# Sorted feed-forward: fourteen shared tiles first, the last batch's routing between them, other routing steps in other slots

### What does this kernel compute?

```python
x = x + attention(layernorm(x))      # 1 head, scores over 1024 x 1024, softmax, row norm at the end
x = x + ffn(layernorm(x))
x = x + state_space(layernorm(x))    # projection, causal convolution of 4 taps, scan, gate, norm, projection
x = x + ffn(layernorm(x))

def ffn(x):                          # swiglu(h) = silu(h[:128]) * h[128:]
    shared = swiglu(x @ sw1 + sb1) @ sw2 + sb2
    probs = softmax(x @ gate_w + gate_b)                 # 8 experts
    p, idx = top_k(probs, 2)
    return shared + sum over the two: p * (swiglu(x @ rw1[idx] + rb1[idx]) @ rw2[idx] + rb2[idx])
```

### Which lines change?

`stream` puts fourteen shared tiles first instead of six. PE starts `experts` as soon as the stage is over, and the steps of `rows_of_last` are laid between the tiles, at given tile numbers n; the y tiles get one PSUM bank instead of two, so that a bank is free for the routing. The zero fill of the tails is issued once the tile map is known, and the wait for the scattered rows stands behind it. In attention and in the state-space block the steps of `r_chain`, of the logits, the turns and the ranks, and GpSimd's scatters move to other t. Behind the first feed-forward `combined` of batches 1 and 2 comes later. In the fence "..." marks parts left out.

```diff
 
         def stream():
 
-            order = [("s", g) for g in range(6)]
-            r, g = 0, 6
+            order = [("s", g) for g in range(NG - 2)]
+            r, g = 0, NG - 2
             while r < NR_T:
...
             what, i = stream()[n]
             return k * NQ + n, what, (k * NR_T + i if what == "r" else i), i
+
+        def bank_h(k, q, j):
+
+            return ((2, 3, 4, 5), (2, 4, 5, 6))[k][2 * (q % 2) + j]
+
+        BANK_Y = (6, 7)
 
         def routed_until(k, n):
...
 
             def tails_cleared(k):
                 sp_.wait_ge(s["r_mp"], k + 1)
-                for par in range(2):
-                    sp_.wait_ge(s["r_sc%d" % par], 16 * 2 * T * (k + 1) * B // 2)
                 for e in range(NE):
                     first = sp_.value_load(runi[0:1, e:e + 1], min_val=0, max_val=NE * REG - GT)
                     sp_.dma_start(xs_dram[bass.ds(first, GT)].rearrange("(p j) c -> p (j c)", j=G4),
                                   zeros[:]).then_inc(s["r_zf"], 16)
                 sp_.wait_ge(s["r_zf"], 16 * NE * (k + 1))
+                for par in range(2):
+                    sp_.wait_ge(s["r_sc%d" % par], 16 * 2 * T * (k + 1) * B // 2)
 
             def rows_for(k, n):
...
             def experts(k):
                 for n in range(NQ):
+                    if n == 6:
+                        rows_shared(routed(k, B - 2))
                     if stream()[n] == ("r", 0):
+                        rows_shared(routed(k, B - 1))
                         tails_cleared(k)
                     rows_for(k, n)
                 all_scattered(k)
 
-            for b in range(B):
+            for b in range(B - 2):
                 rows_shared(routed(0, b))
             sp_.wait_ge(s["a_x"], 2 * B)
...
                 pool.tensor_tensor(nrm[:, 4, h], nrm[:, 3, h], half[:, h], ALU.pow).then_inc(s["a_pw"], 1)
 
             def attend(b, last):
+                if b >= 3:
+                    r_scatter(routed(0, b - 3), 5, T)
                 if b >= 1:
                     r_power(routed(0, b - 1))
                 if not last:
                     rows_power(b + 1, "a")
                 if b >= 2:
-                    r_scatter(routed(0, b - 2), 0, 3)
+                    r_scatter(routed(0, b - 2), 0, 2)
                 norm_power(b, 0)
                 if b >= 2:
-                    r_scatter(routed(0, b - 2), 3, T)
+                    r_scatter(routed(0, b - 2), 2, 5)
                 norm_power(b, 1)
 
             rows_power(0, "a")
             for b in range(B):
                 attend(b, b == B - 1)
+            r_scatter(routed(0, B - 3), 5, T)
...
                 last = isinstance(b, int) and b == B - 1
                 for t in range(T):
                     n = b * T + t
-                    if b >= 3 and t < 4:
-                        r_scatter(routed(1, b - 3), 4 + t, 5 + t)
+                    if t == 2 and b >= 1:
+                        r_power(routed(1, b - 1))
+                    if b >= 3 and t < 3:
+                        r_scatter(routed(1, b - 3), 4 + t, 5 + t if t < 2 else T)
                     if 0 < t < T - 1:
                         carried(b, t, par)
                     if t > 0:
                         root(n - 1, (t - 1) % T)
                     if not (last and t == T - 1):
                         scaled_rows(*follow(b, t, par))
-                    if t == 2 and b >= 1:
-                        r_power(routed(1, b - 1))
-                    if t >= 6 and b >= 2:
-                        r_scatter(routed(1, b - 2), 2 * (t - 6), 2 * (t - 5))
+                    if t >= 4 and b >= 2:
+                        r_scatter(routed(1, b - 2), t - 4, t - 3)
                     if t in (5, 6) and not (isinstance(b, int) and b >= B - 2):
                         rows_power(b + 2, t - 5)
...
                     rows_power(b, hf)
             scaled_rows(0, 0, 0)
             batches(pool, sequence)
+            r_scatter(routed(1, B - 3), 4, T)
             r_power(routed(1, B - 1))
-            r_scatter(routed(1, B - 3), 4, T)
...
                 for n in range(NQ):
+                    rows_of_last(k, n)
                     if n + 2 < NQ:
                         e_rows(k, n + 2)
                     if n + 1 < NQ:
...
                         exps(b, t + 1)
-                    if p and t == 0:
-                        r_turned(p, 2, 7)
-                    if p and t == 2:
-                        r_exp(p)
...
                     if t == T - 2 and not last:
                         rows_hi(b + 1, "a")
                         rows_full(b + 1, "a")
+                    if p and t == 1:
+                        r_exp(p)
                     if r and t in (3, 4):
                         r_norm(r, 4 * (t - 3), 4 * (t - 2))
+                    if r and t == T - 1:
+                        r_turned(r, 2, 7)
                 if not last:
                     queries(b + 1)
                     values(b + 1)
...
-            def rows_of_last(k, bank):
-                r = routed(k, B - 1)
-                r_turned(routed(k, B - 2), 2, bank)
-                r_exp(routed(k, B - 2))
-                r_norm(r, 0, T)
-                for h in range(3):
-                    r_turned(r, h, bank)
-                r_exp(r)
-
-            rows_of_last(0, 7)
+            def rows_of_last(k, n):
+                r, bank = routed(k, B - 1), (7, 3)[k]
+                if n == 1:
+                    r_exp(routed(k, B - 2))
+                if n in (3, 4):
+                    r_norm(r, 4 * (n - 3), 4 * (n - 2))
+                if n in (5, 6, 7):
+                    r_turned(r, n - 5, bank)
+                if n == 9:
+                    r_exp(r)
+
             experts(0)
 
...
                     channels(b, t)
-                    if p and t == 0:
-                        r_turned(p, 2, 3)
-                    if r and t in (6, 7):
-                        r_turned(r, t - 6, 3)
+                    if r and t in (5, 6, 7):
+                        r_turned(r, t - 5, 3)
                     if t == 0 and not last:
                         rows_both(b + 1, 0, 1 - par)
                     if more and c == 2:
                         conv_silu(nb, nh, 0)
                     if t == 1 and not last:
                         softplus_exp(b + 1)
+                    if p and t == 1:
+                        r_exp(p)
                     if t == 4 and not last:
                         decays(b + 1, 1 - par)
-                    if p and t == 4:
-                        r_exp(p)
                     if t == 5 and not last:
                         decay_rows(b + 1)
                     if not (last and t == T - 1):
...
 
-            def rows_of_last(k, bank):
-                r = routed(k, B - 1)
-                r_logits(routed(k, B - 2), 2, bank)
-                r_ranks(routed(k, B - 2), bank)
-                for h in range(3):
-                    r_turn(r, h, bank)
-                    r_logits(r, h, bank)
-                r_ranks(r, bank)
+            def rows_of_last(k, n):
+                r, bank = routed(k, B - 1), (7, 3)[k]
+                if n == 2:
+                    r_ranks(routed(k, B - 2), bank)
+                if n in (5, 6, 7):
+                    r_logits(r, n - 5, bank)
+                if n in (4, 5, 6):
+                    r_turn(r, n - 4, bank)
+                if n == 9:
+                    r_ranks(r, bank)
 
             def e_rows(k, n):
                 q, what, i, own = tile(k, n)
...
-                reached(pe, s["r_db"], q - 1)
+                reached(pe, s["r_db"], q)
                 for j in range(G4):
                     c = slice(j * P, (j + 1) * P)
-                    m = pe.matmul(PS[:, 6 + q % 2, c], gat[:, q % 2, c], w[:, 2 * F:2 * F + D], start=True, stop=True)
+                    m = pe.matmul(PS[:, BANK_Y[k], c], gat[:, q % 2, c], w[:, 2 * F:2 * F + D], start=True, stop=True)
                 m.then_inc(s["r_dy"], 1)
 
             def experts(k):
-                pe.wait_ge(s["r_ps"], (k + 1) * B)
+                pe.wait_ge(s["a_x"], 2 * B) if k == 0 else pe.wait_ge(s["m_x"], NT)
                 e_rows(k, 0)
                 e_rows(k, 1)
                 e_hidden(k, 0)
                         e_rows(k, n + 2)
                     if n + 1 < NQ:
                         e_hidden(k, n + 1)
+                    rows_of_last(k, n)
                     e_output(k, n)
 
             pe.wait_ge(s["ld_s"], 16 * N_S)
...
                         rows_t(b + 1)
-                    if p and t == 0:
-                        r_logits(p, 2, 7)
-                    if p and t == 2:
+                    if p and t == 3:
                         r_ranks(p, 7)
...
                 if not last:
                     queries(b + 1)
                 weigh(b, T - 1)
...
-            rows_of_last(0, 7)
             experts(0)
 
-            pe.wait_ge(s["r_ya"], 2)
+            pe.wait_ge(s["r_ya"], 1)
 
             def rows_t2(b, hf):
...
```

(58 more changed lines are left out.)

### Where does the old version spend its time?

How to read it: one execution, slowest core, us unless ns; L and a number is a source line. 1 busy time by engine, 2 the same in 40 slices (tenths; PEclk the granted TensorE clock), 3 DMA queues, 4 the chain that set the end, 5 groups by cost and what they waited for, 6 DMA issues and landing times. The chain is left out here.

```text
span 1689.0 us, 24173 instructions
## 1 busy us (share of the span) xinstructions
PE 1214.8 (72%) x6780; PEld 975.8 (58%) x6780; DVE 976.9 (58%) x3134; ACT 710.1 (42%) x1621; POOL 870.6 (52%) x1000
## 2 busy tenths in 40 slices
PE   3998778887259987338988788787888525998620
PEld 2887777777236654227777667576776513665410
DVE  4667676765526554155877675766666533664314
ACT  3554545554126654234554444343443212655420
POOL 1014334443436777713554666565757463677760
PEclk9999999999579999659999888897888757999965
DMA  7001000110246655121110202021110034665518
GB/s 160 23 1 35 30 24 31 39 40 35 86 134 185 178 162 150 40 99 51 76 76 1 106 9 109 13 79 52 39 73 20 27 101 142 175 190 150 148 55 278
DMA packets 79895, 144.47 MB, mean 86 GB/s; under 512 B 16882, under 2 KB 37929, under 8 KB 76692
## 3 DMA queue, kind: packets, MB, share of 16 engines
q1 hardware_dynamic: 56236, 105.61, 20.0%
q0 software_dynamic: 18176, 34.14, 6.0%
q10 hardware_dynamic: 5352, 3.17, 1.0%
HBM read 91.45 MB, written 57.42 MB: 88 GB/s over the span
## 5 line engine op out<-in xcount | busy, mean ns | idle before, releaser
L462 POOL DMA_INDIRECT expert_rows<-AF,ids x312 | 309.4, 992 | 156.2 <-ACT AF L636 83.0
L450 POOL DMA_INDIRECT sorted_rows<-xrow,pos x256 | 267.7, 1046 | 109.9 <-issue 78.8
L636 ACT ACTIVATE AF<-AF,shr 128x128 f32<-128x128 f32 x312 | 99.4, 390 | 138.5 <-DMA expert_rows<-AF,ids 137.3
L957 PE MATMUL PS<-AF 128*128 128x512 f32 x312 | 154.4, 619 | 3.6 <-ACT AF L617 3.6
L1159 PE MATMUL PS<-wt,AF 128*128 128x256 f32 x512 | 151.0, 448 | 0.1
L1058 PE MATMUL PS<-AF 128*128 128x128 f32 x1024 | 134.1, 287 | 0.5 <-DVE AF L1624 0.5
L967 PEld LDWEIGHTS PS<-AF 128*128 128x128 f32 x624 | 84.2, 201 | 86.1 <-DVE AF L1448 64.0
L1058 PEld LDWEIGHTS PS<-AF 128*128 128x128 f32 x1024 | 130.4, 204 | 4.6 <-issue 2.3
L1159 PEld LDWEIGHTS PS<-wt,AF 128*128 128x128 f32 x512 | 112.5, 231 | 18.6 <-issue 1.0
L967 PE MATMUL PS<-AF 128*128 128x128 f32 x624 | 89.8, 290 | 39.4 <-DVE AF L1448 39.4
L944 PE MATMUL PS<-mk,AF 128*128 128x128 f32 x440 | 72.1, 291 | 57.5 <-DMA AF<-sorted_rows 48.1
(11 more groups left out here) (282 smaller groups left out, 3016.8 us busy)
## 6 DMA issues: line engine op xcount, KB each, us to landing
AF<-sorted_rows SPq DMA_DIRECT2D x110, 264.0 KB, 3.3
AF<-expert_weights SPq DMA_DIRECT2D x78, 257.0 KB, 2.8
ycb<-expert_rows SPq DMA_DIRECT2D x16, 1024.0 KB, 6.8
AF<-decay_rows SPq DMA_DIRECT2D x8, 2048.0 KB, 7.1
sorted_rows<-xrow SPq DMA_DIRECT2D x16, 528.0 KB, 2.8
expert_rows<-AF,ids POOLq DMA_INDIRECT x312
sorted_rows<-zeros SPq DMA_DIRECT2D x16, 264.0 KB, 2.2
X<-in_L_attn_a_Q_dram SPq DMA_DIRECT2D x8, 512.0 KB, 4.3
```

What stands on the lines that cost most here:

```text
L450: pool.indirect_dma_start(xs_dram, bass.IndirectOffsetOnAxis(ap=pos[:, par, t, n:n + 1], axis=0), xrow[:, par, t, :], None).then_inc(s["r_ ...
L462: pool.indirect_dma_start(y_dram, bass.IndirectOffsetOnAxis(ap=ids[:, i % 6, j:j + 1], axis=0), ybuf[:, i % 3, j * P:(j + 1) * P], None, b ...
L636: act.activation(ybuf[:, i % 3, c], yb1[:, q % 2, c], ACT.Copy, scale=shr[:, i % 6, j:j + 1]).then_inc(s["r_do"], 1)
L957: pe.matmul(PS[:, 2 + 2 * (q % 2) + j, :], w[:, j * F:(j + 1) * F], xTs[:, q % 2, :], start=True, stop=True).then_inc(s["r_dh"], 1)
```

### What were the times without the change?

| | before |
|---|---|
| median of 3 runs | 1696.92 us (1688.48 to 1703.99) |
| the profiled execution's own time | 1690.91 us |
| its span | 1689.0 us |
| PE busy | 1214.8 us (72%) |
| VectorE (DVE) busy | 976.9 us (58%) |
| GpSimd (POOL) busy | 870.6 us (52%) |
| ScalarE (ACT) busy | 710.1 us (42%) |
| attention | to about 427 us |
| first feed-forward: first and last GpSimd issue | 514.94 us, about 716 us |
| state-space block | about 733 to 1343 us |
| second feed-forward: first GpSimd issue | 1440.00 us |

### Did it help?

The edit saved 2.9% of the run time.

The changed kernel takes 1644.7 us (median of 4 runs, 1641.8 to 1653.06) against 1694.38 us for the kernel before (4 runs, 1688.48 to 1703.99; a fourth was added to the three of the table above): a ratio of 0.971, 95% interval 0.965 to 0.977. The profiled execution took 1641.8 us, with a span of 1640.0 us against 1689.0 us.

A forecast was written before the change was run, and what follows sets the result against it. The prediction took PE, working through one queue in order, to be stopped by routing in attention and the state-space block. Its terms, 30 + 35 + 5 - 8 + 5 = 67 us off 1697, gave about 1630 us, between 1595 and 1675.

The forecast's parts named there:

- The ranks' wait in attention goes, about 30 us.: Attention: with the chain in step 0 and ranks in step 3, nearly all 33 us of PE's wait goes, about 30 us.
- The turn's wait in the state-space block goes, 35 of 41 us, and the spread scatters give 5 us more.: State-space block: chain ends before PE's turn, saving 35 of 41 us; spread scatters save 5, half PE's wait for GpSimd's sums.
- The gap from the last scatter to the first routed result shrinks from 32 to about 20 us, by the early zero fill.: Between a stage and its routed tiles: zero fill ahead of the scatters' end shrinks the 32 us gap to about 20.
- The late chains cost 8 us in the first feed-forward and nothing in the second.: Feed-forward starts: chains between shared tiles delay batch 6's scatters about 15 us, batch 7's about 20; 8 us lost, first only.
- The fourteen shared tiles save nothing themselves.: Feed-forward: no saving from the fourteen shared tiles, because GpSimd's four issues a routed tile set the pace as before.
- Starting the next norm after one combined batch gives 5 us.: Behind the first feed-forward: starting the norm after one combined batch saves 5 us.
- the sum of 67 us off: Whole kernel: 30 + 35 + 5 - 8 + 5 = 67 us off 1697, about 1630 us.
- The rival that gave 1720 us: Whole kernel: low PE clock, routed tiles 30 us later per feed-forward, waits only exchanged; about 1720 us; chance of slower 0.03.

### Why was the prediction near, and which step missed?

The kernel went from 1694 to 1645 us, and the main cause is that PE no longer stands at routing steps whose input VectorE has not finished. In attention PE stood 33.3 us at the ranks, in six waits of up to 5.6 us for VectorE's chain, and the stage is now 30.5 us shorter; with those steps put back alone the kernel took 1675.0 us, the stage was 29.5 us longer again, and the wait came back (33.3 us). In the state-space block PE stood 41.0 us at the turn that needed VectorE's place list. With the routing steps and GpSimd's scatters at their old places the block took 588.1 us, with the scatters alone put back 548.8 us, so the steps' slots are worth 39 us there; 588.1 us is 5 us more than the kernel before took, and why stays open. The whole block gained 33.8 us, from 582.7 to 548.9 us: 20.4 us of PE's idle time, and 13.4 us of its busy time for the same matmuls, at a mean granted clock of 0.91 against 0.87. The two starts of the feed-forward took 23 us back.

A routing matmul without its input held up the stage's own matmuls behind it: PE was idle for up to 5.6 us at one of them. The Trainium skill says in "PSUM — Partial Sum Buffer", section "Engine vs sequencer instructions", that matmuls start and complete in program order. The traces agree.

The steps of the prediction, each with what was measured:

- *The ranks' wait in attention goes, about 30 us.* Right: the wait went and the stage ended 30.5 us earlier.
- *The turn's wait in the state-space block goes, 35 of 41 us, and the spread scatters give 5 us more.* The first half was right in that the wait went and the block became shorter; the sum was 40 us and the block gained 33.8 us. The second half failed. PE's wait for GpSimd's sums did not shrink by half, it grew from 10.3 to 44.6 us. The 5 us for the scatters did not show either: with them put back alone the kernel took 1647.4 us, and the block 548.8 against 548.9 us, where traces of the same code differ by up to 5 us. In the trace a row norm's power and four scatters of the routing stand ahead of the sum at step 2. With the old scatter places the wait is still 34.8 us, and with the routing steps back as well, but the power at its new place, it is 15.4 us, so neither of the two explains it alone, and about 19 us of it came with the steps' new slots. What moving the power alone does was not tried.
- *The gap from the last scatter to the first routed result shrinks from 32 to about 20 us, by the early zero fill.* Right: 19.7 us; with the fill put back behind the wait for the scatters it was 32.2 us and the kernel took 1668.8 us.
- *The late chains cost 8 us in the first feed-forward and nothing in the second.* This step failed. They cost 18.1 and 5.1 us, with the 12 us of the early zero fill already taken off. The prediction had batch 6's scatters 15 us late, which was right (16.3 us, counted from the stage's end), but batch 7's only 20 us late: their first is 34.0 us later, their last 30.5 us (87.5 us after the stage's end against 57.0). It had also read batch 7's scatters as starting at 464.5 us; that is the second of them, the first starts at 459.20 us. Most of the 34 us is the place of the chain behind nine tiles: it starts 55.3 us after the stage's end, against 23.3 us before. At the 3.05 us that a shared tile takes where nothing stands between them, nine tiles are 27 us (an estimate), and what was laid between them made them longer. VectorE's 6 us of routing at tile 0 left PE idle for 1.88 us. SyncE's wait for batch 6's place list stood ahead of the next tile's load, which left PE idle for 7.14 us, and the next four matmuls took 3.62 instead of 1.88 us at the low clock. With the last routing in one piece ahead of the tiles batch 7's chain starts 21.6 us after the stage's end, the last scatter 58.3 us, and the kernel took 1608.1 us: laying the steps between the tiles costs 37 us.
- *The fourteen shared tiles save nothing themselves.* Right where it could be tested, and too mild: with the routing done first, six in the lead took 1597.4 us and fourteen 1608.1 us, because the zero fill queues behind their loads, while the routed results take 200 us in either order. How many are best in the changed kernel itself was not tried; its routing steps reach to tile 10, so six would not do there.
- *Starting the next norm after one combined batch gives 5 us.* The stretch shrank by 4.1 us; it was not isolated.

So the sum of 67 us off had the sign and the rough size of its large terms, and came out 18 us above the 49 us measured in the traces: 15 us from the starts of the two feed-forwards, 6 us from the state-space block, less 3 us in small stretches.

The rival that gave 1720 us (PE at its low clock, each feed-forward's routed tiles 30 us later, one wait only exchanged for another) was in part true: one wait was exchanged for another in the state-space block, but the block still gained 34 us; the routed tiles start later, by 18 and 5 us and not by 30; and PE did fall to its low clock, after the 7.14 us in which it was idle.

### What carries over to other kernels?

Where side work is laid into an engine's own queue, put its consumer at least one step behind the end of what feeds it, and read the gain from the wait row of that consumer. In attention it came off the time nearly one for one (33.3 us of wait, 30.5 us of time); in the state-space block a wait for another engine took most of its place, and 41.0 us of wait gave 33.8 us. So ask which wait comes next. Where the side work itself feeds the next critical stage, the rule turned round here: the chain of small steps on three engines ran faster in one piece, and spreading it between tiles to fill idle engines made the routed tiles start 22 and 16 us later than in one piece. Before reordering, follow the queue that only issues DMAs as well; one wait in it holds every load behind it, as the 7.14 us of idle PE show.

### What did the runs show of the hardware?

GpSimd sent its indirect DMAs of 128 rows 1.26 to 1.29 us apart where nothing else held them (0.96 to 0.98 us busy and 0.30 us of issue between). The 156 of a feed-forward's routed tiles took 199.5 to 201.2 us from first to last start, 1.29 to 1.30 us each in the mean, whether shared tiles stood between the routed ones or ahead of them. The 33.3 us and 41.0 us of waits came back to the tenth when the steps went back. PE's matmuls of 128x512 took 1.88 us for four at a granted clock of 1.00, and 3.62 us right after PE had been idle for 7.14 us, with a granted clock of 0.50 from 431 to 433 us.
